# Down projection of an octonion FFN: a shared product of component sums in three of four pairs

**Trace summary.** The page is one execution under the profiler, slowest core; times in us unless marked ns, Lnnn a source line. Parts: engine busy times, 40 slices in busy tenths (PEclk is TensorE's granted clock), DMA queues, the critical chain, the costliest instruction groups (busy, mean ns, idle before and its releaser), DMA issues.

```text
span 271.3 us, 4859 instructions
## 1 busy us (share of the span) xinstructions
PE 259.2 (96%) x1715; PEld 156.1 (58%) x1715; DVE 140.0 (52%) x389; ACT 83.9 (31%) x146; POOL 97.9 (36%) x101
## 2 busy tenths in 40 slices
PE   7889999999999999999999999999999999999990
PEld 3468666786786787878877774333334333333670
DVE  3483747665635673377822454323663412361696
ACT  1277457661322214465612122212121212113200
POOL 0797980000300000001730554457735352221482
PEclk9999999999999999999999999999999999999996
DMA  7946566999306467629399999147999999994994
GB/s 263 403 176 240 181 204 185 306 349 295 119 1 247 142 196 207 179 83 349 121 374 412 388 394 400 66 130 239 390 403 421 418 419 413 423 384 143 387 372 163
DMA packets 24824, 74.50 MB, mean 275 GB/s; under 512 B 5707, under 2 KB 7531, under 8 KB 20448
## 3 DMA queue, kind: packets, MB, share of 16 engines
q1 hardware_dynamic: 19888, 63.83, 63.9%
q0 software_dynamic: 3472, 7.81, 7.8%
q10 hardware_dynamic: 1440, 2.56, 2.5%
HBM read 63.23 MB, written 17.66 MB: 298 GB/s over the span
## 4 chain that ended last, share of the span: by engine, by line
PE 72%; DMA 9%; DVE 8%; issue 4%; POOL 3%; ACT 2%; SPq 2%; DVEq 0%
PE bank L1768 27%; PE bank L1652 8%; PE bank L1818 7%; PE bank L1566 6%; PE bank L1637 5%; PE bank L1741 4%; DMA yg<-y_tab,recs 3%; POOL slots L794 3%; PE bank L1917 3%; DMA slots<-kept,sid 2%; DVE acc L1433 2%; DMA base<-in_base 2%; DMA y_tab<-yv 2%; PE bank L1672 2%; PE bank L1458 2%
## 5 line engine op out<-in xcount | busy, mean ns | idle before, releaser
L1768 PE MATMUL bank<-wbuf,xT 128*32 128x512 f32 (+1 forms) x432 | 74.2, 598 | 0.1
L1818 PE MATMUL bank<-md,hid 128*128 128x512 f32 x176 | 50.1, 418 | 0.0
L1768 PEld LDWEIGHTS bank<-wbuf,xT 128*32 128x32 f32 (+1 forms) x432 | 20.0, 122 | 37.7 <-issue 36.7
L794 POOL DMA_INDIRECT slots<-kept,sid x16 | 16.4, 1023 | 64.2 <-DVE sid L1194 60.9
L1230 DVE COPY xT<-bank 128x512 f32<-128x512 f32 x20 | 13.8, 691 | 45.0 <-PE bank L1741 44.9
L1818 PEld LDWEIGHTS bank<-md,hid 128*128 128x128 f32 x176 | 31.2, 189 | 8.7 <-issue 3.7
L1020 ACT ACTIVATE res<-bank,recs 128x512 f32<-128x512 f32 x20 | 13.7, 687 | 69.4 <-PE bank L1768 69.4
L1652 PE MATMUL bank<-by_pair,ty 128*128 128x512 f32 x128 | 32.1, 395 | 0.0
L809 POOL DMA_INDIRECT r_tab<-res,recs x17 | 17.2, 1011 | 29.8 <-ACT res L1020 28.0
L801 POOL DMA_INDIRECT yg<-y_tab,recs x20 | 20.4, 1019 | 20.9 <-DMA y_tab<-yv 12.8
L1652 PEld LDWEIGHTS bank<-by_pair,ty 128*128 128x128 f32 x128 | 23.5, 188 | 5.4 <-issue 0.6
(11 more groups left out here) (210 smaller groups left out, 323.9 us busy)
## 6 DMA issues: line engine op xcount, KB each, us to landing
wbuf<-in_w SPq DMA_DIRECT2D x32, 1024.0 KB, 12.3
by_pair<-y_tab SPq DMA_DIRECT2D x64, 128.0 KB, 2.8
y_tab<-plain SPq DMA_DIRECT2D x16, 256.0 KB, 3.0
r_tab<-in_zero SPq DMA_DIRECT2D x1, 4096.0 KB, 24.2
wbuf<-r_tab SPq DMA_DIRECT2D x8, 512.0 KB, 8.0
acc<-in_x SPq DMA_DIRECT2D x1, 2048.0 KB, 9.2
y_tab<-yv SPq DMA_DIRECT2D x8, 256.0 KB, 3.9
out<-acc ACTq DMA_DIRECT2D x8, 256.0 KB, 3.5
```

Of the source, the lines that this page charges most:

```text
L794: pool.indirect_dma_start(out=slots, out_offset=bass.IndirectOffsetOnAxis(ap=sid[:, j, k:k + 1], axis=0), in_=rec[:, j, k], in_offset=None ...
L1768: v = mm(RS[t % 2][p0:p0 + w], xT[x_slot(t)][:, c, p0:p0 + w], wbuf[buffer(r)][:, c], start=(c == 0), stop=(c == DC - 1))
L1818: v = mm(DN[j % 2][:], hid[:, t, part, c], md[:, c], start=(c == 0 and part == 0), stop=(c == HC - 1 and part == 1))
```

**Timings so far.**

- time, three runs: 273.99 us (273.07 to 275.03)
- the profiled execution: 273.1 us, span 271.3 us
- TensorE (PE) busy: 259.2 us (96%)
- VectorE (DVE), ScalarE (ACT), GpSimd (POOL) busy: 140.0, 83.9, 97.9 us
- down projection, line 1818: 176 matmuls, 50.1 us
- expert products, line 1768: 432 matmuls, 74.2 us

**Computes.**

```python
def ternary_dequant(W):
    scale = jnp.mean(jnp.abs(W))
    Wq = scale * jnp.clip(jnp.round(W / scale), -1.0, 1.0)
    return W + jax.lax.stop_gradient(Wq - W)

def oct_ternary_linear(xp, W):
    Wq = ternary_dequant(W)
    M = jnp.einsum('jik,jod->koid', S_OCT, Wq)
    return jnp.einsum('...id,koid->...ko', xp, M)
...
gate = oct_ternary_linear(xp, w_gate).reshape(B, T, -1)
up = oct_ternary_linear(xp, w_up).reshape(B, T, -1)
h = jax.nn.silu(gate) * up
hp = h.reshape(B, T, 8, h.shape[-1] // 8)
out = oct_ternary_linear(hp, w_down).reshape(B, T, D)
...
x = x + _L0_ffn_ref(_L0_cond_ref(x, cond_128, L0_cond_weight, L0_cond_c_weight, fside_S_0), L0_ffn_w_gate, L0_ffn_w_up, L0_ffn_w_down)
x = x + _L1_ffn_ref(_L1_cond_ref(x, cond_128, L1_cond_W0, ...), L1_ffn_gate_w, L1_ffn_expert_w, L1_ffn_expert_b)
```

**Modification.** Components are taken in pairs (0,1), (2,3), (4,5), (6,7). For three of the four input pairs GpSimd adds the two hidden chunks (`add_hidden`), and ScalarE and VectorE split the sum in two parts. Each token tile then multiplies the three sums with `md_both` (256 columns, in a bank of its own, `summed`), and each of the six chunks with `md_each` (256 columns, scattered to four of the eight output components by `outputs_of`). VectorE adds the shared product to both outputs of each pair (`add_summed`, two operations per tile). The fourth pair and the 3 remaining chunks keep their 512-column products. GpSimd builds the tables in 24 operations where it was 16. The second half of x is loaded after the first half's down projection, and the expert biases after the last store of y; the order of pairs becomes 1, 2, 3, 0. Hunks on addresses, counts of semaphores and the tables' layout are left out here.

```diff
+PAIR_ORDER = (1, 2, 3, 0)
+SUMMED = 3
+KEPT_APART = OCT - 2 * SUMMED
+PAIR_OUT = NPAIR * OUT8
+DOWN_OPS = 2 + 2 * SUMMED + SUMMED * NPAIR + 2 * KEPT_APART
...
+def single_terms(b, e):
+
+    outs, signs, kinds = [], [], []
+    for a in range(NPAIR):
+        for y, (of, terms) in enumerate(pair_terms(a, b)[1:]):
+            if of == e:
+                p_ = 2 * (a ^ b)
+                outs.append(2 * a + y)
+                signs.append(terms[p_ + 1])
+                kinds.append(int(terms[p_ + 1] == terms[p_]))
+    assert len(set(kinds)) == 1 and outs[0] + outs[3] == outs[1] + outs[2]
+    return outs, signs, kinds[0]
...
-        r_md = region(HC * D * 4)
-        md = put("md", [P, HC, D], F32R, r_md)
+        MD = (RC + KEPT_APART) * D * 4 + 3 * SUMMED * PAIR_OUT * 4 + 2 * HALF * 4
+        r_md = region(MD)
+        down = Cursor(r_md, MD)
+        md = down.put("md", [P, RC + KEPT_APART, D], F32R)
+        md_both = down.put("md_both", [P, SUMMED, PAIR_OUT], F32R)
+        md_each = down.put("md_each", [P, 2 * SUMMED, PAIR_OUT], F32R)
+        combined = put("combined", [P, 2, PAIR_OUT], BF16, down.at)
+        hid_sum_last = down.put("hid_sum_last", [P, 2, HALF], F32R)
...
+        def outputs_of(i, bank_):
+
+            b, e = PAIR_ORDER[i // 2], i % 2
+            outs = single_terms(b, e)[0]
+            whole = bank_[:]
+            return bass.AP(whole.tensor, whole.offset + OUT8 * outs[0],
+                           [whole.ap[0], [OUT8 * (outs[2] - outs[0]), 2], [OUT8 * (outs[1] - outs[0]), 2], [1, OUT8]])
...
-            sp.dma_start(eb[:], a["eb"]).then_inc(eb_in, 16)
...
-            sp.dma_start(acc[:], a["x"].rearrange("(j p) d -> p j d", p=P)).then_inc(acc_in, 16)
+            x_rows = a["x"].rearrange("(j p) d -> p j d", p=P)
+            sp.dma_start(acc[:, 0:TPH], x_rows[:, 0:TPH]).then_inc(acc_in, 16)
...
+                if j == TPH - 1:
+                    sp.wait_ge(d_mm, TPH)
+                    sp.dma_start(acc[:, TPH:NT], x_rows[:, TPH:NT]).then_inc(acc_in, 16)
...
+            sp.dma_start(eb[:], a["eb"]).then_inc(eb_in, 16)
...
+            def down_tables():
+
+                pool.wait_ge(kara_in, 16)
+                pool.wait_ge(tern_main, 3)
+                of_pairs = tern[:, 2, 0:DOWN_MAIN].rearrange("p (c z d) -> p c z d", z=2, d=OUT8)
+                for kind, op in enumerate((ALU.subtract, ALU.add)):
+                    nc.gpsimd.tensor_tensor(combined[:, kind].rearrange("p (c d) -> p c d", d=OUT8), of_pairs[:, :, 1], of_pairs[:, :, 0], op).then_inc(md_done, 1)
+                pool.wait_ge(md_done, 2)
+                for i in range(2 * SUMMED):
+                    b, e = PAIR_ORDER[i // 2], i % 2
+                    src = combined[:, single_terms(b, e)[2]].rearrange("p (x y d) -> p x y d", x=2, y=2)
+                    if b >> 1 & 1:
+                        src = src[:, ::-1]
+                    if b & 1:
+                        src = src[:, :, ::-1]
+                    signs = sgn[:, i, 0:NPAIR].rearrange("p (x y) -> p x y", y=2).unsqueeze(3).to_broadcast([P, 2, 2, OUT8])
+                    nc.gpsimd.tensor_tensor(md_each[:, i].rearrange("p (x y d) -> p x y d", x=2, y=2), src, signs, ALU.mult).then_inc(md_done, 1)
+                for s in range(SUMMED):
+                    for a_ in range(NPAIR):
+                        (j, v), = pair_terms(a_, PAIR_ORDER[s])[0].items()
+                        nc.gpsimd.tensor_scalar(md_both[:, s, OUT8 * a_:OUT8 * (a_ + 1)], tern[:, 2, OUT8 * j:OUT8 * (j + 1)], float(v), None, ALU.mult).then_inc(md_done, 1)
                 four = "p (x y z d) -> p x y z d"
-                for x in range(2):
-                    src = tern[:, 2, 0:DOWN_MAIN].rearrange(four, x=2, y=2, z=2)[:, x ^ (i >> 2)]
-                    if i >> 1 & 1:
-                        src = src[:, ::-1]
-                    if i & 1:
-                        src = src[:, :, ::-1]
-                    to = md[:, RC + i].rearrange(four, x=2, y=2, z=2)[:, x]
-                    signs = sgn[:, i, OCT // 2 * x:OCT // 2 * (x + 1)].rearrange("p (y z) -> p y z", y=2)
-                    nc.gpsimd.tensor_tensor(to, src, signs.unsqueeze(3).to_broadcast([P, 2, 2, OUT8]), ALU.mult).then_inc(md_done, 1)
+                for i in range(KEPT_APART):
...
+            def add_hidden(half, pair):
+
+                pool.wait_ge(h_done, HC * half + RC + 2 * pair + 2)
+                if half == 0 and pair == 0:
+                    pool.wait_ge(md_done, DOWN_OPS)
+                nc.gpsimd.tensor_tensor(hid_added[half][pair][:], htmp[:, 0], htmp[:, 1], ALU.add).then_inc(csum_done, 1)
...
-            for i in range(OCT):
-                down_main(i)
+            down_tables()
+            for pair in range(SUMMED):
+                add_hidden(0, pair)
...
+                add_hidden(1, pair)
             for j in range(TPH):
                 keep_record(j)
             for i in range(2):
...
+            def hid_sum_hi(half, pair):
+
+                act.wait_ge(csum_done, hid_sums_added(half, pair))
+                nc.scalar.activation(hid_sum(half, pair)[:, 0], hid_added[half][pair][:], ACT.Copy).then_inc(sums_hi, 1)
...
+                pair = (n % HC - RC) // 2 - 1
+                if 0 <= pair < SUMMED:
+                    dve.wait_ge(csum_done, hid_sums_added(n // HC, pair))
...
+            def hid_sum_lo(half, pair):
+
+                dve.wait_ge(sums_hi, hid_sums_split(half, pair))
+                low_part = hid_sum(half, pair)[:, 1]
+                nc.vector.tensor_tensor(low_part, hid_added[half][pair][:], hid_sum(half, pair)[:, 0].bitcast(F32), ALU.subtract).then_inc(sums_lo, 1)
+
+            def add_summed(j):
+
+                if j % TPH == 0:
+                    dve.wait_ge(acc_in, 16 * (j // TPH + 1))
+                dve.wait_ge(k_mm, TRIOS * (j // TPH + 1) + j + 1)
+                to = acc[:, j].rearrange("p (a y d) -> p a y d", y=2, d=OUT8)
+                for y in range(2):
+                    ins = nc.vector.scalar_tensor_tensor(to[:, :, y], BT[:, 0:PAIR_OUT].rearrange("p (a d) -> p a d", d=OUT8), sud[:, 0:1], to[:, :, y], ALU.mult, ALU.add)
+                ins.then_inc(acc_done, 1)
+
             def acc_evac(j):
-                if j == 0:
-                    dve.wait_ge(acc_in, 16)
                 dve.wait_ge(d_mm, j + 1)
+                dve.wait_ge(acc_done, 2 * j + 1)
...
+                    if 1 <= a <= SUMMED:
+                        hid_sum_lo(half, a - 1)
...
+            def summed(j):
+
+                half, t = divmod(j, TPH)
+                if t == 0:
+                    pe.wait_ge(silu_done, HC * (half + 1))
+                    pe.wait_ge(sums_lo, hid_sums_split(half, SUMMED - 1))
+                else:
+                    pe.wait_ge(acc_done, 2 * j - 1)
+                if t >= 2:
+                    pe.wait_ge(yt_done, j - 1)
+                for s in range(SUMMED):
+                    for part in range(2):
+                        v = mm(BT[:, 0:PAIR_OUT], hid_sum(half, s)[:, part, P * t:P * (t + 1)], md_both[:, s], start=(s == 0 and part == 0), stop=(s == SUMMED - 1 and part == 1))
                 v.then_inc(k_mm, 1)
...
+                    i = c - RC
+                    if 0 <= i < 2 * SUMMED:
+                        to, of = outputs_of(i, DN[j % 2]), md_each[:, i].rearrange("p (x y d) -> p x y d", x=2, y=2)
+                    else:
+                        to, of = DN[j % 2][:], md[:, c if i < 0 else c - 2 * SUMMED]
                     for part in range(2):
-                        v = mm(DN[j % 2][:], hid[:, t, part, c], md[:, c], start=(c == 0 and part == 0), stop=(c == HC - 1 and part == 1))
+                        v = mm(to, hid[:, t, part, c], of, start=(c == 0 and part == 0), stop=(c == HC - 1 and part == 1))
                     if c == HC - 1:
                         v.then_inc(d_mm, 1)
+                    if c == 0:
+                        summed(j)
```

More of the change, by code:

```diff
@@ L122, in tile_of @@
 def tile_of(a, y, bp):
-    return tuple(pair_terms(a, 2 * bp + s)[1 + y][0] for s in range(2))
+    return tuple(pair_terms(PAIR_ORDER[a], 2 * bp + s)[1 + y][0] for s in range(2))
+def single_terms(b, e):
[9 more added lines that the diff above has]
+    return outs, signs, kinds[0]
 def pairs(rank, pos, n):
@@ L309, in build_adaln_ffn @@
         tables = Cursor(region(TABLES), TABLES)
-        rest_tab = [tables.put(f"rest{m}", [P, R, RC, P], F32R) for m in range(2)]
         tk = tables.put("tk", [P, NPAIR, 2, 2, MAIN], F32R)
@@ L314, in build_adaln_ffn @@
         sums = tables.put("sums", [P, 2, 2, HALF], F32R)
+        r_rest = tables.at
+        rest_tab = [tables.put(f"rest{m}", [P, R, RC, P], F32R) for m in range(2)]
         r_h = region(2 * HC * HALF * 4)
         hid = put("hid", [P, TPH, 2, HC, P], F32R, r_h)
-        r_md = region(HC * D * 4)
-        md = put("md", [P, HC, D], F32R, r_md)
+        MD = (RC + KEPT_APART) * D * 4 + 3 * SUMMED * PAIR_OUT * 4 + 2 * HALF * 4
```

(102 more changed lines are left out.)

**After the run.** New time over old: 1.0339, so slower.

The changed kernel took 283.51 us (median of four runs, 281.45 to 284.90) where the kernel before took 274.51 us beside it: a ratio of 1.0339 (95% interval 1.0298 to 1.0381), 9.0 us slower. Disturbed runs are left out of every ratio; of the experiment with both edits these are six of its ten, so that its ratio rests on four.

The account below looks back on a forecast made before the run. The prediction took TensorE to bound the down projection, with the second half waiting for gathered rows. It summed 273.99 + 0.7 (rows later) - 0.3 (shorter last tile) to about 274.4 us, range 270.8 to 278.0 us.

Parts of the forecast that it names:

- a tile saves 0.55 us, and 1.9 us of it reach the second half: Down projection: narrower matmuls save TensorE about 0.55 us a tile, 2.2 us per half; 1.9 of the first half's count.
- the stores start 4.6 us later in the stage: Second half, GpSimd: three additions ahead of the record stores move their start from 127.56 to near 132.1 us.
- the DMA queues give 2 us back: Record stores and loads behind expert weights: the later start finds DMA queues further drained, recovering an estimated 2 us.
- a quicker down projection only waits for the rows: Second half: TensorE's saving is off the path; it idles some 4 us before gathered rows, which land 0.7 us later.

Follow-up runs that it names:

- both edits: Changed kernel with pair order 2, 3, 1, 0, its loads first, and the second half's three additions on VectorE instead of GpSimd: ratio 0.9965 to the kernel before.

**Why the prediction was wrong.**

The prediction was 274.4 us with a range of 270.8 to 278.0; the kernel takes 283.5. It priced the down projection and the delay of the record stores, and gave the new order of the pairs no price.

**The main cause is the order of the pairs, 1, 2, 3, 0 in place of 0, 1, 2, 3: alone it costs 5 to 6 of the 9.0 us.** This is the term that the prediction left out. Pairs 0 and 1 read the class of `by_pair` tiles that SyncE loads first, pairs 2 and 3 the other. SyncE issues the 32 loads of a half from 24.5 to 46.3 us and TensorE wants the second pair's tiles at 45.2 us. With pair 2 in second place it waits 3.46 us there, and at a mean clock of 0.65 the next 3.44 us of work take 4.89. With this order alone put into the kernel before, it waited 4.20 us there and took 279.52 us beside 273.60 (ratio 1.0181). With the changed kernel's order turned to 2, 3, 1, 0 and the matching loads first, it took 277.25 us, 6.3 us less. The prediction's sum starts at the down projection and has no term for this.

**The step "a tile saves 0.55 us, and 1.9 us of it reach the second half" was right in the price and wrong in what passes on.** 12 matmuls of 256 columns on the six chunks take 1.44 us from start to start (140.62 to 142.06), 0.12 each, as priced. The first half's down projections took 34.41 us where they took 36.02, 1.6 us less and not 2.2; the gap of 0.6 is about the size of a longer wait for the ranking of the third tile (1.21 us, was 0.54). And 1.3 us of the 1.6 was given back in the second half's pairs, where TensorE waits 0.94 us for ScalarE, which is behind VectorE. So 0.3 us reached the second half's down projection where 1.9 was counted.

**The step "the stores start 4.6 us later in the stage" held but was low.** The first record store moved from 127.56 to 136.40 us; without the 3.3 us by which the second half starts late, that is 5.6 us. The third addition itself cost what was priced (1.44 us until the first store, 1.5 predicted). What was low is the delay of the chunks that it needs, 0.7 us predicted: they end at 134.88 us and not 129.91, 1.7 us later in the stage. GpSimd's additions hold VectorE up: two differences beside one of them take 2.39 us, and 1.29 us with the addition on VectorE itself. With the second half's additions on VectorE the stores start at 131.46 us and the kernel took 279.27 us, 4.2 less.

**The step "the DMA queues give 2 us back" was right in kind and low.** From the first record store to the landing of the first gathered rows it took 31.3 us before (127.56 to 158.85) and takes 26.4 us now (136.40 to 162.77), so 4.9 us came back: nothing in the stores (5.60 us, now 6.01), 3.7 us between the first record load and the first gather (8.10 us, now 4.41), and 1.3 us in the gather.

**The step "a quicker down projection only waits for the rows" held, but its end failed.** With the pairs in the order 2, 3, 1, 0 and their loads first, the rows land 0.3 us later than in the kernel before, 0.7 was predicted, and TensorE waits 3.0 us ahead of them, 4 was predicted. But the wait was counted as free. The granted clock was 0.50 from 160 to 165 us, half speed, and the stretch from the first to the third transposes of gathered rows took 15.5 us and not 12.9. With 12 useless matmuls in the place of this wait the clock stayed at 1.00, this stretch took 12.6 us beside a 1.68 us wait for the last y, and the kernel took 274.79 us, 2.5 less. In kind this agrees with the Trainium skill, TensorE: Matmul & The Clock Gate, section "HAM oscillation — how this bites in real kernels", which tells of a wait for DMA that puts the next work at the lower clock.

**The late records bite in a place that the prediction did not follow.** Behind the record loads SyncE issues three weight loads and then the store of tile 5 of y, now at 159.26 us and not 150.76. The store frees the buffer that the last tile of y needs. ScalarE writes it at 171.24 us, TensorE waits 2.20 us, and runs at a mean clock of 0.57 from 172 to 180 us: 5.6 us in all. With this store issued ahead of the weights the wait was gone and the third transposes came 6.9 us earlier, but the kernel, at 280.72 us, was only 2.8 us faster: the expert products then waited 2.1 us for weights, and behind one of these waits, of 1.10 us, the clock was at 0.68 for 5.3 us.

The losses do not add up one by one, since less of one turns into more of another: with the order turned, or with the second half's additions on VectorE, TensorE waits longer for the gathered rows (3.00 and 1.80 us, where it was 1.08). With both edits the kernel is at 0.9965 of the one before (0.9914 to 1.0015, on four of ten runs; the median of all ten is 276.07 us): the narrower products bring no gain that can be measured. That their gain ends in the wait for the rows, 2.37 us in that kernel's profiled execution, fits the traces but was not tested by itself.

**What to carry to other kernels.**

When a change renumbers a loop, check each load that feeds it: here swapping which pair comes second cost more than all the arithmetic that was saved. Before pricing a saving on the busy engine, look for the next fixed arrival on its path; where it lands ahead of that, the saving turns into idle time, and the clock may be lower behind it, so that the work after it costs more. A delay on an engine that issues in order must be followed to everything queued behind it, small stores that free buffers above all.

**What the runs showed of the hardware that I had not expected.**

Short waits were enough to lower TensorE's granted clock, and not always. Behind waits of 2.20, 3.00 and 3.46 us it fell, to means of 0.57, 0.50 and 0.65 in stretches of 5 to 8 us behind them; behind one of 1.80 us, with the additions on VectorE, it fell to 0.62 from 165 to 170 us; behind one of 1.10 us, with the stores ahead of the weights, it was 0.68 in the next 5.3 us. But behind 1.08 us in the changed kernel, 1.42 us in the kernel before with the new order, and 1.68 us in the kernel with the 12 added matmuls it stayed at 1.00. So the length of the wait alone does not sort these cases. Above 1.00 no clock was seen, and 0.50 is the lower of the two levels, 1.2 of 2.4 GHz.

Beside a GpSimd addition of 128x512 fp32 (1.26 to 1.69 us in the second half) a VectorE operation took up to about 1.1 us longer, even a tiny one: one of 128x32 took 1.26 us beside an addition of 1.30 us, at 128.22 us, where the same operation had taken 0.24 us in the kernel before. The Trainium skill, SBUF — State Buffer, section "SBUF: two separate sides", describes a port pair that the two engines share as a lock for a whole instruction; the stretched operations agree with that.

A store of 256 KB issued behind 3 MB of weight loads held its buffer for 12.0 us (issued at 159.26, the buffer written again from 171.24), with the DMA engines busy throughout (1.02 of the window 169 to 172 us).
